# Outer attention: the softmax reciprocal moved from ScalarE to VectorE, in four column pieces, with denominators and contexts in one tile each

**Profile.** How to read it: one execution, slowest core, us unless ns; L and a number is a source line. 1 busy time by engine, 2 the same in 40 slices (tenths; PEclk the granted TensorE clock), 3 DMA queues, 4 the chain that set the end, 5 groups by cost and what they waited for, 6 DMA issues and landing times.

```text
span 2477.2 us, 32022 instructions; the slowest of 8 cores (2457.4 to 2477.2 us)
## 1 busy us (share of the span) xinstructions
PE 2158.2 (87%) x9936; PEld 863.2 (35%) x9936; DVE 985.2 (40%) x1431; ACT 1180.3 (48%) x1461; POOL 781.6 (32%) x991
## 2 busy tenths in 40 slices
PE   4899999999988777776999999997778699999995
PEld 2422222222223432222444444442223244444443
DVE  4644444444415646656212222125665422222213
ACT  2169999999994226664231111014666333111100
POOL 2232222222204536566112511225555511321100
PEclk9899999999999889888999999999988799999996
DMA  8120000000015400020643465420002344445437
GB/s 212 26 44 9 10 1 9 10 1 1 16 54 111 157 5 13 5 39 1 98 61 54 71 101 77 95 42 9 9 5 39 55 69 65 77 75 77 82 60 246
DMA packets 59359, 135.73 MB, mean 55 GB/s; under 512 B 6464, under 2 KB 11072, under 8 KB 59200
## 3 DMA queue, kind: packets, MB, share of 16 engines
q0 software_dynamic: 45376, 84.95, 22.6%
q1 hardware_dynamic: 13824, 48.75, 6.1%
HBM read 201.83 MB, written 16.78 MB: 88 GB/s over the span
## 4 chain that ended last, share of the span: by engine, by line
PE 67%; ACT 10%; DMA 7%; issue 7%; DVE 5%; POOL 3%; DVEq 0%; SPq 0%; ACTq 0%; POOLq 0%
PE SC L1471 22%; PE CX L1543 6%; PE FL L1543 6%; PE CX L656 6%; PE SC L642 5%; ACT E L695 5%; PE FL L542 4%; PE FL L974 3%; PE SC L479 2%; PE CX L1147 2%; DMA x1s<-xt 2%; PE SC L938 2%; DMA wvo<-wv_r 2%; ACT Ei L1122 1%; PE SC L1111 1%
## 5 line engine op out<-in xcount | busy, mean ns | idle before, releaser
L1471 PE MATMUL SC<-hn,w 128*128 128x512 bf16 x2752 | 615.5, 386 | 47.5 <-ACT hn L1384 16.2
L695 ACT ACTIVATE E<-SC,negB 128x1024 bf16<-128x1024 f32 x512 | 538.8, 1118 | 24.1 <-PE SC L642 21.2
L1471 PEld LDWEIGHTS SC<-hn,w 128*128 128x128 bf16 x2752 | 272.0, 99 | 390.2 <-issue 78.2
L1485 ACT ACTIVATE gg<-SC,params 128x512 bf16<-128x512 f32 x168 | 115.2, 687 | 445.7 <-PE SC L1471 445.6
L1507 DVE SCALAR_TENSOR_TENSOR h<-SC,params,gg 128x512 bf16<-128x512 f32 (+1 forms) x176 | 131.9, 750 | 489.6 <-ACT gg L1485 480.4
L656 PE MATMUL CX<-E,va 128*128 128x512 bf16 x1024 | 304.2, 381 | 1.2 <-DVE CB L731 0.9
L642 PE MATMUL SC<-qT,kT 64*128 64x512 bf16 x1024 | 201.0, 386 | 39.0 <-ACT E L695 31.9
L1122 ACT ACTIVATE Ei<-SC,negBi 128x1024 bf16<-128x1024 f32 x144 | 154.0, 1083 | 68.1 <-PE SC L1111 67.6
L542 PE MATMUL FL<-hT,wqk 128*128 128x512 bf16 x512 | 178.9, 386 | 0.0
L578 POOL TENSOR_TENSOR sq<-qraw 128x512 bf16<-128x512 bf16 x64 | 66.5, 1038 | 350.1 <-DVE qraw L553 350.1
L1441 POOL DMA_DIRECT2D w<-w1g_t x84 | 44.8, 533 | 375.1 <-PE SC L1471 373.6
(11 more groups left out here) (142 smaller groups left out, 2578.6 us busy)
## 6 DMA issues: line engine op xcount, KB each, us to landing
w<-w_t POOLq DMA_DIRECT2D x64, 352.0 KB, 5.8
w<-w1a_t POOLq DMA_DIRECT2D x84, 256.0 KB, 4.9
w<-w1g_t POOLq DMA_DIRECT2D x84, 256.0 KB, 4.0
ctxT<-x SPq DMA_DIRECT2D x16, 512.0 KB, 18.3
xt<-x SPq DMA_DIRECT2D x16, 512.0 KB, 4.7
x1s<-xt SPq DMA_DIRECT2D x16, 512.0 KB, 5.5
xr<-x1s SPq DMA_DIRECT2D x16, 512.0 KB, 5.8
out<-xr SPq DMA_DIRECT2D x16, 512.0 KB, 6.6
```

The costliest lines, as they stand in the source:

```text
L695: e.activation(E[n % 4], SC[n % 2], AF.Exp, bias=negB[:, g % 2:g % 2 + 1], scale=0.125).then_inc(*ex.up(g, n))
L1471: m = e.matmul(ps, w1[slot][:, c * 128:(c + 1) * 128], hn[:, c, hf * 512:(hf + 1) * 512], start=c == 0, stop=c == 7)
L1485: e.activation(gg[hf], SC[1][:, hf * 512:(hf + 1) * 512], AF.Gelu, bias=b1g_sb[:, l, u:u + 1]).then_inc(*f_gl.up(l, ms, u, hf))
```

**Old kernel.**

| what | value |
|---|---|
| median of 3 runs (lowest to highest) | 2481.31 us (2475.65 to 2489.61) |
| the profiled execution: its time, span of its slowest core | 2479.38 us, 2477.2 us |
| spans of the 8 cores | 2457.4 to 2477.2 us |
| busy over the whole span: TensorE, VectorE, ScalarE, GpSimd | 2158.2, 985.2, 1180.3, 781.6 us |
| busy in the stretch of 240 to 320 us (pairs with projections) | 76.35, 35.40, 76.32, 20.96 us of 80 |
| busy in the stretch of 700 to 760 us (last pair) | 49.21, 8.09, 59.70, 0.00 us of 60 |
| granted TensorE clock in both stretches | 1.00 |

**Computes.**

```python
def reference(x, ...):                       # x: [8, 2048, 1024]
    x = x + _L0_attn_ref(_layernorm(x), Wq, bq, Wk, bk, Wv, bv, Wo, bo)
    x = x + _L0_ffn_ref(_layernorm(x), ...)  # 2 layers: windowed attention, gated network
    return x

def _L0_attn_ref(h, ...):                    # 16 heads, head width 64
    q, k, v = heads(h @ Wq + bq), heads(h @ Wk + bk), heads(h @ Wv + bv)
    q, k = rope3d(q), rope3d(k)
    attn = softmax(einsum('bhqd,bhkd->bhqk', q, k) * hd ** -0.5)
    ctx = einsum('bhqk,bhkd->bhqd', attn, v)
    return ctx.reshape(B, N, D) @ Wo + bo
```

**Modification.** ScalarE no longer makes the reciprocal. VectorE now brings contexts and denominators together: four copies of 64 partitions, two from each bank of CX, put both contexts in CA and both denominators in CB, each on the partitions of its head. The signal that frees a bank comes with the second copy from it. Then VectorE makes `rden` from CB with its own reciprocal, in four pieces of 128 columns, after its other work of the steps 4, 6, 8 and 10 of the slice. The multiplication is now one operation of 128 partitions where it was two of 64.

```diff
@@ -695,54 +695,40 @@
             e.activation(E[n % 4], SC[n % 2], AF.Exp, bias=negB[:, g % 2:g % 2 + 1],
                          scale=0.125).then_inc(*ex.up(g, n))
 
-        def act_recip(e, g, s, part):
-            before = (g, s - 1) if s else (g - 1, 3) if g else None
-            if part == 0:
-                e.wait_ge(*cx_ev.at(g, s, 0))
-                if before:
-                    e.wait_ge(*dn_r.at(*before))
-                e.activation(lden[0:64, :], CA[64:128, :], AF.Ln).then_inc(*dn_l.up(g, s, 0))
-            elif part == 1:
-                e.wait_ge(*cx_ev.at(g, s, 1))
-                e.activation(lden[64:128, :], CB[0:64, :], AF.Ln).then_inc(*dn_l.up(g, s, 1))
-            else:
-                e.wait_ge(*dn_l.at(g, s, 1))
-                if before:
-                    e.wait_ge(*cx_out.at(*before, 1))
-                e.activation(rden, lden, AF.Exp, scale=-1.0).then_inc(*dn_r.up(g, s))
-
         def act_outer(e):
             for g in range(DC):
                 for n in range(64):
                     act_exp(e, g, n)
-                    if n % 16 in (4, 6, 8) and (g or n >= 16):
-                        act_recip(e, *((g, n // 16 - 1) if n >= 16 else (g - 1, 3)), n % 16 // 2 - 2)
                 if g + 1 < DC:
                     act_bound(e, g + 1)
-            for part in range(3):
-                act_recip(e, 7, 3, part)
-
-        def dve_ctx_evict(e, g, s):
+
+        def dve_ctx_evict(e, g, s, h):
+
             e.wait_ge(*cx_mm.at(g, s))
-            if g or s:
-                e.wait_ge(*cx_out.at(*(g, s - 1, 1) if s else (g - 1, 3, 1)))
+            if h == 0 and (g or s):
+                e.wait_ge(*cx_out.at(*(g, s - 1) if s else (g - 1, 3)))
                 e.wait_ge(*dn_r.at(*(g, s - 1) if s else (g - 1, 3)))
-            e.tensor_copy(CA, CX[:, 0:512]).then_inc(*cx_ev.up(g, s, 0))
-            e.tensor_copy(CB, CX[:, 512:1024]).then_inc(*cx_ev.up(g, s, 1))
+            own, other = slice(64 * h, 64 * h + 64), slice(64 - 64 * h, 128 - 64 * h)
+            bank = CX[:, h * 512:(h + 1) * 512]
+            e.tensor_copy(CA[own, :], bank[own, :]).then_inc(*cx_ev.up(g, s, h, "ctx"))
+            e.tensor_copy(CB[own, :], bank[other, :]).then_inc(*cx_ev.up(g, s, h))
+
+        def dve_ctx_recip(e, g, s, part):
+            c = slice(part * 128, (part + 1) * 128)
+            e.wait_ge(*cx_ev.at(g, s, 1))
+            e.reciprocal(rden[:, c], CB[:, c]).then_inc(*dn_r.up(g, s, part))
+            dn_r.up(g, s, by=0)
 
         def dve_ctx_scale(e, g, s):
             e.wait_ge(*dn_r.at(g, s))
-            e.wait_ge(*cx_ev.at(g, s, 1))
-            for h, c in ((0, CA), (1, CB)):
-                p = slice(64 * h, 64 * h + 64)
-                e.tensor_tensor(ctxT[p, g, s * 512:(s + 1) * 512], c[p, :], rden[p, :],
-                                ALU.mult).then_inc(*cx_out.up(g, s, h))
+            e.tensor_tensor(ctxT[:, g, s * 512:(s + 1) * 512], CA, rden, ALU.mult).then_inc(*cx_out.up(g, s))
 
         def dve_outer(e):
             for g in range(DC):
                 for n in range(64):
                     if n % 16 == 2 and (g or n >= 16):
-                        dve_ctx_evict(e, *(g, n // 16 - 1) if n >= 16 else (g - 1, 3))
+                        dve_ctx_evict(e, *(g, n // 16 - 1) if n >= 16 else (g - 1, 3), 0)
+                        dve_ctx_evict(e, *(g, n // 16 - 1) if n >= 16 else (g - 1, 3), 1)
                     if g + 1 < DC:
                         j, r = divmod(n, 7)
                         if r == 0 and j >= 1 and j <= 8:
@@ -751,11 +737,16 @@
                             dve_qk_sin(e, g + 1, j - 1)
                         if r == 4 and j >= 1 and j <= 8:
                             dve_qk_max(e, g + 1, j - 1)
+                    if n % 16 in (4, 6, 8, 10) and (g or n >= 16):
+                        dve_ctx_recip(e, *(g, n // 16 - 1) if n >= 16 else (g - 1, 3), n % 16 // 2 - 2)
                     if n % 16 == 11 and (g or n >= 16):
                         dve_ctx_scale(e, *(g, n // 16 - 1) if n >= 16 else (g - 1, 3))
                 if g + 1 < DC:
                     dve_bound(e, g + 1)
-            dve_ctx_evict(e, 7, 3)
+            for h in range(2):
+                dve_ctx_evict(e, 7, 3, h)
+            for part in range(4):
+                dve_ctx_recip(e, 7, 3, part)
             dve_ctx_scale(e, 7, 3)
 
         def pool_outer(e):
@@ -805,7 +796,7 @@
             e.memset(xfT[:, :, 0:1], 0.0).then_inc(*col0.up("xf"))
             e.memset(xb[:, :, 0:1], 0.0).then_inc(*col0.up("xb"))
             pool_wvi(e, 0)
-            e.wait_ge(*cx_out.at(7, 3, 1))
+            e.wait_ge(*cx_out.at(7, 3))
             for h in range(3):
                 pool_wqi(e, 0, h)
             e.wait_ge(*bor.at("bo"))
@@ -825,7 +816,7 @@
                         if t >= 2:
                             e.wait_ge(*x1.at(t - 2, h))
                         if t % 4 == 0 and h == 0:
-                            e.wait_ge(*cx_out.at(7, t // 4, 1))
+                            e.wait_ge(*cx_out.at(7, t // 4))
                         for c in range(DC):
                             if t == 0 and h == 0:
                                 e.wait_ge(*wo_ld.at(DC - 1))
```

**Outcome.** Run time went up by 1.0%.

The kernel after is slower: the ratio to before is 1.0101, with a 95% interval of 1.0086 to 1.0117, about 25 us (runs at 2505.4, 2506.0 and 2506.5 us against some 2480 us). Runs in which the cores of a die were slowed as a whole are left out of this ratio; they lift the plain median of the kernel after to 2555.6 us.

What follows compares the result with a forecast made beforehand. The prediction took TensorE and ScalarE, both nearly full in the outer attention, as the bound. Its terms summed as -19 - 7 + 33 + 2 = +9 us, giving 2490 us, range 2470 to 2506.

Steps and rivals of the forecast that it cites:

- relief of ScalarE, 27 slices with projections: Outer attention: taking 1.9 us of reciprocal off ScalarE returns at most TensorE's 0.7 us wait per slice, 19 us won.
- relief in the last pair: Last head pair, without projections: ScalarE alone sets the pace, so 4 x 1.9 us, about 7 us, are won.
- late release, 27 slices with projections: Mid-slice, in-order TensorE stands for the second bank, free 1.2 us later, hardly hidden: 27 x 1.2 = 33 us lost.
- longer chain at the end: Last slice: four copies, four reciprocals and one scaling stand in series, some 2 us more than before.
- A copy of 64 partitions takes as long as one of 128: Eviction of CX: half-height copies are no shorter, so four instead of two free the second bank 1.2 us later.
- The strongest way to the other side: TensorE's slack absorbs the longer eviction: half hidden about 2473 us, all 2457 us; chance 0.18 for faster by over 0.5%.

**Why the forecast came near, and what its sum missed.**

The main cause of the slower time is that TensorE stands for the copies out of its context accumulator. The change makes four copies of 64 partitions where two of 128 stood, and the second bank comes free only with the fourth: its first matmul starts 2.99 us behind the start of the first copy, where it was 1.44 us. TensorE's wait for these copies rose from 0.9 to 42.2 us in the outer attention. With both banks copied whole first, and the denominators brought together by two later copies within SBUF, the same reciprocals on VectorE gave 2457.1 us, 23 us faster than before; with the four copies alone, and the reciprocal left on ScalarE, the kernel took 2520.8 us, 40 us slower. The kernel after, with both, took some 2506 us.

The forecast was 9 us slower, 2490 us, within 2470 to 2506, with a chance of 0.40 for slower by over 0.5% and 0.42 for within 0.5%. The measured 25 us (1.0%) have the sign of the sum, but not the outcome held most likely, and the time lies on the upper bound. The mechanism of the sum is the right one. Two costs stood in it at nothing, the late release in the last pair and the clock, and together they are 14 us; that the range still covers them is luck in part.

Up to the end of the outer attention the runs price each term. The kernel with the banks freed early (both copied whole first) stands between the two others: before to it is the relief, from it to the kernel after is the late release.

| us | forecast | measured |
|---|---|---|
| relief of ScalarE, 27 slices with projections | -19 | -20.9 |
| relief in the last pair | -7 | -8.6 |
| late release, 27 slices with projections | +33 | +35.0 |
| late release, last pair | 0 | +5.6 |
| falls of the clock | 0 | +8.6 |
| longer chain at the end | +2 | +2.6 |
| sum, to the end of the last scaling | +9 | +22.3 |

The measured column is of core 3 before and after, and of core 1 with the early release, and the falls of the clock, at the price told below, are taken out of the two lines above theirs; the cores of one kernel agree as said under the table of the slices.

- **The relief of ScalarE gives back only TensorE's wait for it, 0.7 us a slice.** Right on average. Though 1.9 us of work had left ScalarE, the first slice of a pair became 0.69 us shorter with the banks freed early (19.53 to 18.84 us). But the wait is not spread evenly: before the change TensorE waited 0.4 us for exponentials in the first slice, and 1.2 and 1.1 us in the third and fourth, and these became 1.17 and 1.28 us shorter. The second won nothing, since a rotation now waits 0.65 us for VectorE there.
- **A copy of 64 partitions takes as long as one of 128, so the second bank comes free 1.2 us later.** The first half is right (689 against 681 to 692 ns), the size is not: the two copies of before started 0.61 us apart, the four start 0.71 to 0.73 us apart, each only when the one ahead has ended, and the delay is 2.99 - 1.44 = 1.55 us. The Trainium skill, "VectorE: DVE Perf Modes", section "Two Vector instructions with no wait between them", gives as a model that an instruction whose input or output starts at another quadrant (a group of 32 partitions) than the last one's in that memory is held until the earlier ones have finished. The traces agree: the copies here change between partitions 0 and 64, and whole copies in the same place started 0.61 us apart.
- **Hardly any of the stand is hidden in the 27 slices with projections, +33 us.** Right in size (35.0 us), but by two errors that cancel in part, a delay too small and too little hidden: 27 x 1.55 would be 42 us. Against the kernel with the banks freed early, the late release costs 1.56 us in the first and the fourth slice of a pair and 1.14 in the third, but 0.86 in the second, where that kernel has its wait of the rotation. The table of slices shows a smaller loss in the third and fourth slices (none, and 0.28 us) than in the first (0.87): the relief is larger in both, by 0.5 and 0.6 us, and in the third 0.4 us of the stand are hidden besides.
- **In the last pair 4 x 1.9, about 7 us, are won, and no cost of the eviction is booked there.** The size of the relief is right, but this step failed where it booked no eviction. TensorE stands for the copies in the last pair too, and though ScalarE sets the pace there, it then stands 1.50 us for the next scores. With the banks freed early a slice went from 18.24 to 16.15 us, 2.1 less for 1.9 us of work taken off; in the kernel after it is 17.72 us, 0.52 less. The late release took back 5.6 us of the 8.6 won.
- **At the end some 2 us more.** Right: from the first copy of the last slice to the end of its scaling it was 4.5 us (761.26 to 765.74) and is 7.1 us (780.86 to 787.99).
- **What the sum did not have: the clock.** After the longer stand of TensorE its granted clock fell in some slices from 2.4 to 1.2 GHz for 3.4 us. Slices of the same kind in the same kernel tell the price: 21.7 against 20.19 us (4 times on core 3), 20.32 against 18.82, 18.73 against 17.72, together 6.05 + 1.5 + 1.0, some 8.6 us. With the second bank freed by the third copy (TensorE's stand 0.71 us shorter) no core's clock fell in the outer attention, and the kernel took 2479.1 us, 27 us less than with the fourth. Up to the last slice's first copy it was 27.6 us ahead: 8.6 us for the falls and 19.0 for shorter slices.

The strongest way to the other side had been that TensorE's slack, since it no longer waits for ScalarE, takes up half or all of the longer stand. It took up 0.4 us in each third slice of a pair. The two halves of the change do not simply add: in the first slice of a pair the reciprocal's move is worth 0.69 us with the banks freed early (19.53 to 18.84) and 0.41 with them freed late (20.81 to 20.40). That part of the late release lies in waits for the exponentials that TensorE has anyway is a likely reason, and not shown.

The comparison of whole times is less sharp than that of the outer attention. The mean over the eight cores of the profiled execution is 2467.0 us before and 2492.8 after: some 22 us arise up to the end of the last scaling and some 4 in the stages behind it, where the instructions are the same. These stages take between 1694 and 1712 us on the cores of one execution of the kernel before, and on core 3 itself they were 12.4 us shorter after the change; the slowest core is another one. What the 4 us are stays open.

Two more things stay open. Which slices the clock falls in is not explained: fourth slices with the same instructions ran with and without a fall. And with the whole copies first 27.5 us were won up to the end of the last scaling (mean of the cores), but the stages behind it took 6.6 us more. Their granted clock from 790 us on was 0.937 on average, 0.942 before and 0.936 after the change; whether the earlier end has to do with it was not tried.

**What to carry to other kernels.**

An accumulator's copies must be judged by the moment at which the last bank comes free, not by their own length: copy each bank whole, once, and rearrange in SBUF behind the release. When two engines are both nearly full, relief of one is worth the other's wait for it (here 0.7 of 1.9 us on average), while a new wait of the in-order one counted nearly in full here (1.56 us for a bank 1.55 us later in the first and fourth slices of a pair, 1.14 in the third), also in the last pair, which another engine bounds. And look at the clock: through it the longer stand of TensorE cost another 8.6 us.

**What the runs showed of the hardware.**

- A reciprocal of VectorE over 128 partitions x 128 columns, f32, took 0.94 us, four of them back to back 3.39 us; a multiplication of f32 SBUF data with a bf16 result, 128 x 512, took 0.69 us in the last pair and 0.77 us on average between 240 and 560 us.
- A copy of 64 partitions x 512 f32 columns out of PSUM took 0.69 us, the same from SBUF to SBUF 0.42 us. So the rearrangement is also cheaper behind the release. The Trainium skill, "VectorE: DVE Perf Modes", section "The perf-mode tier table (the rule you actually need)" with its part "Why PSUM operands drop a tier", has an f32 copy within SBUF at twice the base rate and one from PSUM at the base rate; the traces agree in direction, 0.42 against 0.69 us.
- TensorE's granted clock fell from 1.00 to 0.50 behind stands of 0.65 and 1.07 us between 447 and 450 us, and was back at 1.00 3.4 us after it fell; behind stands of 0.29 and 1.06 us, at 488 to 490 us, it did not fall. One fall in the outer attention of core 2, and with the four copies alone those of the last pair on the slowest core, lasted 6.8 us. What decides this, the runs do not show.
